# Decoder layer, 128 sequences on one core: the setup spread into the first steps, in order of first use

## The chip, the cores and the metric

One core of a Trainium2 chip runs the whole kernel. The time is device time in microseconds for one execution; a change of under 0.3% (3 us) is about what a measurement of this kernel cannot tell from none. Five instruction queues matter: TensorE (PE, with its weight loads PEld), VectorE (DVE), ScalarE (ACT), GpSimd (POOL) and SyncE (SP), which issues every DMA of this kernel. Engines meet only in semaphores.

## The reference

`x` is 128 sequences of 64 positions by 128 features, f32; `ctx` has the same shape. The layer is

```python
x = x + attn(layernorm(x))          # 16 heads of 64, rotary embedding on q and k, causal softmax
x = x + xattn(layernorm(x), ctx)    # 16 heads of 8, biases on q, k, v and out
x = x + clip(layernorm(x) @ sign(W).T * scale + bias, -100, 100)
```

## The kernel before, in words

Two sequences make a tile of 128 rows, so there are 64 tiles (`NT`). The work on one tile is cut into small operations, each with a stage number, and every engine runs `step(s)` again and again: in step `s`, an operation of stage `k` works on tile `s + 1 - k`. Within a step each engine has a fixed order of operations, written out by hand; a wait on a semaphore stands ahead of each. So up to ten tiles are in flight, and an engine that waits holds up all that stands behind it in its order. Steps 1 to 11 are straight-line code, steps 12 to 61 a loop that holds two steps, and steps 62 to 72 straight-line code again (`run`). In front of these, the kernel before has steps -1 and 0 mixed with its setup.

PSUM is three double banks (`slot`) and two banks (`bank`), each shared by several operations in turn. `read_out` gives the semaphore that says that the previous holder was read. For the first tiles this matters: slot 1 is held by V, then Q, then the transposed probabilities, then the attention output; slot 2 by K and the cross scores.

The path of tile 0 is: load `x_in`, statistics (DVE L687, L721), inverse root (POOL L769, L771), `shift` and `xn` (ACT L543, L564), transpose (PE L421), copies `xnT` and `xnT_hi` (ACT L577, L578), the projections Q and K (PE L342, 16 half matmuls for each of the two, in f32), the rotary products `q_sin`, `q_cos`, `k_sin`, `k_cos` (DVE L640). The halves of each head are swapped by four DMAs from SBUF to SBUF (`q_swap`, `k_swap`, L285 and L286) and added on POOL (`qT` L781, `kT` L798). Then PE makes V (L348 to L350; in the kernel's order V of tile n stands ahead of Q and K of tile n+1), the masks and scores (L357, L367), DVE `pmax` and `shifted` (L663, L672), ACT `exps` (L581) and the copy `v` (L584), and so on through the output projection (L383), the cross attention (L434 to L400) and the feed-forward layer.

The setup before: 

- SP issues, in this order, `x_in` of tile 0, the identity, `w_k`, four pieces of the rotary tables, `w_q`, `w_v`, the mask and `x_in` of tile 1. Then it waits until all three large weights have landed (L326), issues 13 further loads (`rest_loads`, L328: `w_o`, the cross attention's and the feed-forward layer's), and comes to its step 0 and the load of `x_in` for tile 2.
- PE transposes the rotary tables (L520), and then waits for tile 0.
- ACT copies the tables (L620, L621), copies `w_v` rounded into `wv_hi` (L624, after `w_v` has landed), makes bfloat16 copies of identity and mask, and runs its step 0, which begins with tile 0's `shift` (it needs `nmean` from DVE). Then it waits for all 13 loads and runs step 1.
- DVE subtracts `wv_lo` (L755), takes the statistics of tile 0 (its step 0), waits for all 13 loads, prepares `fw` and `cbk_j` (L758 to L761), and then runs step 1, where `nmean` of tile 0 stands (L681).
- POOL waits for all 13 loads ahead of its step 1.

Of the kernel before, what the change touches and what calls it, by code (L numbers as in the profile page):

```python
# [14 lines left out]
P = 128  # L15
D = 128
# [16 lines left out]
def decoder_layer(nc, x, ctx_t, w_q, w_k, w_v_in, w_o, c_wq, c_wk, c_wv, c_wo, c_bq, c_bk, c_bv,  # L33
# [6 lines left out]
    with ExitStack() as ctx:  # L40
# [3 lines left out]
        def sem(name):  # L44
# [137 lines left out]
        d_to_mv, g_to_clip, s_to_q, s_to_k, s_to_c = map(  # L182
            sem, ["d_to_mv", "g_to_clip", "s_to_q", "s_to_k", "s_to_c"])
# [25 lines left out]
        def run(eng, body):  # L209
            for s in range(1, LOOP_FROM):  # L210
# [9 lines left out]
        in_slot0 = [(7, a_cpT), (7, a_coT), (3, d_sub)]  # L220
        c_probs_t_psum = c_attend_psum = scores_psum = slot[0]
        V, Q, PROBS_T, ATTEND = range(4)
        in_slot1 = [(3, a_v), (2, d_q), (4, a_pT), (4, a_oT)]
        v_psum = q_psum = probs_t_psum = attend_psum = slot[1]
        K, C_SCORES = range(2)
        in_slot2 = [(2, d_k), (5, d_csub)]
        k_psum = c_scores_psum = slot[2]
        X2_T, OUT, FFN, X1_T, C_Q = range(5)
        in_bank0 = [(9, a_x2T), (5, d_x1), (9, a_f), (5, a_x1T), (5, a_cq)]
        x2_psum = out_psum = ffn_psum = x1_psum = c_q_psum = bank[0]  # L230
        X_T, C_K, C_V, C_OUT = range(4)
        in_bank1 = [(2, a_xT), (5, a_ck), (6, a_cv), (7, d_x2)]
        x_psum = c_k_psum = c_v_psum = c_out_psum = bank[1]

        def read_out(held, me, s):
# [6 lines left out]
            return rope_ready, 1  # L242
# [27 lines left out]
        def _(sp):  # L270
            sp.dma_start(x_in[0][:], x[0:P, :]).then_inc(x_loaded[0], 16)
            sp.dma_start(ident[:], ident_in).then_inc(ident_loaded, 16)
            sp.dma_start(w_qk[1][:], w_k).then_inc(w_in[1], 16)
# [3 lines left out]
            sp.dma_start(w_qk[0][:], w_q).then_inc(w_in[0], 16)  # L277
# [10 lines left out]
            def step(s):  # L288
                tx = Tile(s.base, s.off + 2)
                t2, t3, t5, t10 = (s.tile(stage) for stage in (2, 3, 5, 10))  # L290
# [13 lines left out]
                if t2.exists():  # L304
                    sp.wait_ge(d_qsin, t2.n + 1)
                    if t2.exists(1):
                        sp.wait_ge(g_q, t2.n)
                    sp.sem_inc(s_to_q)
                    swap(q_swap, q_sin, q_swapped)
                if t10.exists():  # L310
                    if not t10.looped:
                        sp.wait_ge(g_y, t10.n + 1)
                    sp.dma_start(out[bass.ds(t10.n * P, P), :], y[t10.par][:]).then_inc(y_stored[t10.par], 16)
                if t3.exists():
                    if not t3.looped:
# [19 lines left out]
        def _(pe):  # L335
# [74 lines left out]
            def step(s):  # L410
                t2, t3, t4, t5, t6, t7, t9 = (s.tile(stage) for stage in (2, 3, 4, 5, 6, 7, 9))
                if t9.exists():
                    if not t9.looped:
                        pe.wait_ge(*read_out(in_bank0, X2_T, s))
                    pe.wait_ge(a_xn[2], t9.n + 1)
                    transpose(x2_psum[:, 0:P], x2n[:], ident[:]).then_inc(t_x2T, 1)  # L416
                if t2.exists():
                    pe.wait_ge(*read_out(in_bank1, X_T, s))
                    if not t2.looped:
                        pe.wait_ge(a_xn[0], t2.n + 1)  # L420
                    transpose(x_psum[:, 0:P], xn[:], ident[:]).then_inc(t_xT, 1)  # L421
                if t3.exists():
                    pe.wait_ge(*read_out(in_slot1, V, s))
                    if not t3.looped:
                        pe.wait_ge(g_xlo, t3.n + 1)
                    if not t3.exists(1):
                        pe.wait_ge(dve_setup, 1)
                    projection(v_psum, t3).then_inc(t_v, 1)
                if t5.exists():
                    pe.wait_ge(*read_out(in_bank1, C_K, s))  # L430
                    if not t5.exists(1):
                        pe.wait_ge(rest_in, ALL_REST)
                    pe.wait_ge(ctx_loaded[t5.par], t5.landed)
                    mm(c_k_psum[:, 0:P], cwk[:], ctxT[t5.par][:], start=True, stop=True).then_inc(t_ck, 1)  # L434
                if t7.exists():
                    pe.wait_ge(*read_out(in_slot0, C_PROBS_T, s))
                    pe.wait_ge(g_cprobs, t7.n + 1)
                    transposes(c_probs_t_psum, cprobs[:].rearrange("p h k -> p (h k)")).then_inc(t_cpT, 1)
                if t5.exists():
                    if not t5.looped:  # L440
                        pe.wait_ge(*read_out(in_bank0, OUT, s))
                    if not t5.exists(1):
                        pe.wait_ge(rest_in, ALL_REST)
                    if not t5.looped:
                        pe.wait_ge(a_oT, t5.n + 1)
                    out_proj(t5).then_inc(t_out, 1)
                if t2.exists():
                    pe.wait_ge(*read_out(in_slot1, Q, s))
                    if not t2.looped:
                        pe.wait_ge(a_xT, t2.n + 1)  # L450
                    if not t2.exists(1):
# [435 lines left out]
```

## Time and profile before

| | us |
|---|---|
| median of 3 runs | 987.17 (986.58 to 988.91) |
| the profiled execution | 987.84 |
| its span in the profile | 986.0 |
| busy in the span: PE, DVE, POOL, ACT | 936.9, 879.4, 805.6, 715.2 |

The profiled execution is 0.67 us above the median, and 1.84 us of it lie outside the span. Busy time of an engine is the time in which one of its instructions ran; a matmul's end is modelled. In a row of the timeline the first number is the start in us from the span's start, the second the time that the row covers, and the bracket at its end is how long the engine stood idle before it and what released it.

### The profile page before, as it was taken

What the parts mean: (1) busy time and instruction counts of PE and PEld (TensorE: products, weight loads), DVE (VectorE), ACT (ScalarE), POOL (GpSimd) and SP (SyncE); (2) the same over time, 40 slices, a digit from 0 to 9 for tenths busy, and PEclk for the clock granted to TensorE, in tenths of its full rate; (3) what the DMA queues carried; (4) which work ended last, traced back from release to release, by engine and by line L of the source; (5) the groups of instructions that cost most, each with busy time, mean ns of one, the idle gap of its engine ahead of it and who ended that gap; (6) DMA issues with size and microseconds to landing.
All of it is one profiled execution on the core that took longest, in us unless ns stands there. A gap on an engine that the chain in (4) does not pass through costs nothing.

```text
span 986.0 us, 45696 instructions
## 1 busy us (share of the span) xinstructions
PE 936.9 (95%) x18882; PEld 846.4 (86%) x18882; DVE 879.4 (89%) x1476; ACT 715.2 (73%) x1542; POOL 805.6 (82%) x967
## 2 busy tenths in 40 slices
PE   1799999999999999999999999999999999999975
PEld 1788888899899899989989998999999899989863
DVE  1789999989999999999999999999999999999862
ACT  2167777778778777877787787778778777877773
POOL 1567888888898889888888988898898889888764
PEclk9899999999999999999999999999999999999996
DMA  3444334334333433443343334334343433433300
GB/s 121 102 100 101 88 82 99 88 80 101 89 92 86 106 81 86 100 95 89 82 106 82 90 94 100 86 80 106 85 93 88 106 80 84 102 93 88 86 16 15
DMA packets 64403, 87.45 MB, mean 89 GB/s; under 512 B 13536, under 2 KB 47456, under 8 KB 64352
## 3 DMA queue, kind: packets, MB, share of 16 engines
q1 hardware_dynamic: 64352, 86.73, 37.2%
q8 instruction: 38, 0.62, 0.3%
q14 instruction: 13, 0.11, 0.0%
HBM read 15.37 MB, written 4.19 MB: 20 GB/s over the span
## 4 chain that ended last, share of the span: by engine, by line
PE 90%; DMA 2%; SPq 2%; POOL 2%; issue 2%; ACT 1%; DVE 1%; POOLq 0%; ACTq 0%; DVEq 0%
PE slot L342 23%; PE bank L383 11%; PE slot L407 11%; PE slot L391 6%; PE slot L376 6%; PE slot L367 6%; PE slot L400 5%; PE slot L348 3%; PE slot L349 3%; PE slot L350 3%; PE bank L476 3%; PE slot L357 2%; PE bank L416 2%; PE bank L434 2%; PE bank L465 1%
## 5 line engine op out<-in xcount | busy, mean ns | idle before, releaser
L342 PE MATMUL slot<-xnT,w_qk 128*128 128x128 f32 x2048 | 243.7, 278 | 3.6 <-ACT v L584 3.1
L342 PEld LDWEIGHTS slot<-xnT,w_qk 128*128 128x128 f32 x2048 | 238.1, 195 | 4.8 <-ACT v L584 3.9
L823 POOL TENSOR_TENSOR cprobs<-cexps,cinv 128x1024 f32<-128x1024 f32 x64 | 121.8, 1903 | 68.5 <-DVE cinv L660 65.1
L781 POOL TENSOR_TENSOR qT<-q_cos,q_swap 128x1024 f32<-128x1024 f32 x64 | 152.0, 2376 | 9.5 <-DMA q_swap<-q_sin 7.3
L798 POOL TENSOR_TENSOR kT<-k_cos,k_swap 128x1024 f32<-128x1024 f32 x64 | 151.7, 2371 | 0.7 <-DMA k_swap<-k_sin 0.7
L787 POOL TENSOR_TENSOR probs<-exps,pinv 128x1024 f32<-128x1024 f32 x64 | 122.1, 1907 | 12.7 <-DVE pinv L690 12.7
L383 PE MATMUL bank<-wo,oT 128*128 128x128 f32 x1024 | 124.8, 275 | 0.0
L383 PEld LDWEIGHTS bank<-wo,oT 128*128 128x128 f32 x1024 | 119.4, 192 | 0.0
L771 POOL TENSOR_TENSOR rstd<-veps,neg_half 128x1 f32<-128x1 f32 x192 | 105.6, 550 | 15.0
L594 ACT ACTIVATE ck_j<-bank,cbk_j,jmask 128x128 f32<-128x128 f32 x256 | 97.0, 467 | 0.0
L570 ACT COPY oT<-slot 128x1024 f32<-128x1024 f32 x64 | 64.9, 1014 | 34.2 <-PE slot L376 34.2
L640 DVE TENSOR_TENSOR q_sin<-slot,rope_s 128x1024 f32<-128x1024 f32 x64 | 78.3, 1224 | 11.0 <-PE slot L342 7.1
L769 POOL TENSOR_TENSOR veps<-mv,eps 128x1 f32<-128x1 f32 x192 | 36.6, 191 | 58.5 <-DVE mv L707 29.1
L675 DVE TENSOR_REDUCE cmax<-slot 128x16 f32<-128x1024 f32 x64 | 77.6, 1213 | 6.3 <-PE slot L391 6.2
L684 DVE TENSOR_REDUCE psum_<-exps 128x16 f32<-128x1024 f32 x64 | 78.1, 1220 | 5.6 <-ACT exps L581 4.2
L553 ACT COPY pT<-slot 128x1024 f32<-128x1024 f32 x64 | 64.9, 1014 | 24.7 <-PE slot L407 24.7
L663 DVE TENSOR_REDUCE pmax<-slot 128x16 f32<-128x1024 f32 x64 | 78.1, 1220 | 4.6 <-PE slot L367 4.2
L640 DVE TENSOR_TENSOR k_sin<-slot,rope_s 128x1024 f32<-128x1024 f32 x64 | 77.7, 1214 | 0.5 <-PE slot L342 0.3
L640 DVE TENSOR_TENSOR k_cos<-slot,rope_c 128x1024 f32<-128x1024 f32 x64 | 77.6, 1213 | 0.3 <-POOL kT L798 0.3
L672 DVE TENSOR_TENSOR shifted<-slot,pmax 128x1024 f32<-128x1024 f32 x64 | 77.7, 1214 | 0.1
L751 DVE TENSOR_REDUCE csum<-cexps 128x16 f32<-128x1024 f32 x64 | 77.4, 1209 | 0.4 <-ACT cexps L599 0.4
L640 DVE TENSOR_TENSOR q_cos<-slot,rope_c 128x1024 f32<-128x1024 f32 x64 | 77.7, 1214 | 0.0
(92 smaller groups left out, 2287.3 us busy)
## 6 DMA issues: line engine op xcount, KB each, us to landing
q_swap<-q_sin SPq DMA_DIRECT2D x256, 128.0 KB, 2.4
k_swap<-k_sin SPq DMA_DIRECT2D x256, 128.0 KB, 2.3
x_in<-in_x SPq DMA_DIRECT2D x64, 64.0 KB, 1.7
x_res<-in_x SPq DMA_DIRECT2D x64, 64.0 KB, 1.9
ctxT<-in_ctx_t SPq DMA_DIRECT2D x64, 64.0 KB, 1.8
out_y<-y SPq DMA_DIRECT2D x64, 64.0 KB, 1.8
w_qk<-in_w_k SPq DMA_DIRECT2D x1, 512.0 KB, 3.9
w_qk<-in_w_q SPq DMA_DIRECT2D x1, 512.0 KB, 3.8
```

The lines of the kernel that those rows point to most:

```text
L342: last = mm(cols, w[:, pair * P:(pair + 1) * P], xT[:], start=True, stop=True)
L383: last = mm(out_psum[:, 0:D], oT[t.par][:, pair, :], wo[:, pair, :], start=pair == 0, stop=pair == PAIRS - 1)
L407: last = transpose(to, squares_of, ident[:])
L594: last = nc.scalar.activation(ck_j[:, j, :], c_k_psum[:, 0:P], ACT.Identity, bias=cbk_j[:, j:j + 1], scale=jmask[:, j:j + 1])
L640: return tt(by_head(dst[:], SEQ), by_head(psum[:], SEQ), table[:].unsqueeze(1).broadcast_to([P, H, SEQ]), ALU.mult)
L663: reduce(pmax[:], by_head(scores_psum[:], SEQ), AX_X, ALU.max).then_inc(d_max, 1)
L684: reduce(psum_[:], exps[:], AX_X, ALU.add).then_inc(d_sum, 1)
L771: tt(rstd[k][:], veps[k][:], neg_half[:], ALU.pow).then_inc(g_rstd[k], 1)
L781: tt(qT[:], q_cos[:], q_swap[:], ALU.add).then_inc(g_q, 1)
L787: tt(probs[:], exps[:], for_heads(pinv, SEQ), ALU.mult).then_inc(g_probs, 1)
L798: tt(kT[:], k_cos[:], k_swap[:], ALU.add).then_inc(g_k, 1)
L823: tt(cprobs[:], cexps[:], for_heads(cinv, SEQ), ALU.mult).then_inc(g_cprobs, 1)
```

## The change

All of the setup goes into the steps. `run` starts at step -1 on every engine and the two separate calls are gone. Each setup operation stands in the step, and at the place in the engine's order, of the first tile that needs it. To let that be written, the stages are renumbered for each engine (PE's by 2, ACT's and DVE's by 1, POOL's and SP's not). Within an engine the sequence of operations over the tiles is the same as before; but the loop of PE now begins two tiles later in that sequence, and the loops of ACT and DVE one tile later.

What changes place:

- SP: `w_q` is issued in third place and `w_k` after the rotary tables; `x_in` of tile 1 goes ahead of `w_v`. The 13 further loads follow the mask with no wait for the large weights. In the steps, `x_in` moves from the end of a step to the next step's second place, behind the load of `ctxT`. That load gets a wait on `t_cv` in the loop too, where it had none. Five `sem_inc` on semaphores that nobody waits for are added to SP's step.
- PE: the transposes of the rotary tables come after the transpose of tile 0.
- ACT: the copies of the tables are gone; `wv_hi` and the bfloat16 copies follow `xnT` of tile 0. No wait for the 13 loads.
- DVE: the copies of the tables come here, behind `nmean` of tile 0; `wv_lo` comes behind `q_cos` of tile 0; `fw` and `cbk_j` and the wait for the 13 loads come behind `pmax` of tile 0.
- POOL: no wait for the 13 loads.

```diff
         @block.sync
             sp.dma_start(ident[:], ident_in).then_inc(ident_loaded, 16)
-            sp.dma_start(w_qk[1][:], w_k).then_inc(w_in[1], 16)
+            sp.dma_start(w_qk[0][:], w_q).then_inc(w_in[0], 16)
...
-            sp.dma_start(w_qk[0][:], w_q).then_inc(w_in[0], 16)
+            sp.dma_start(w_qk[1][:], w_k).then_inc(w_in[1], 16)
+            sp.dma_start(x_in[1][:], x[P:2 * P, :]).then_inc(x_loaded[1], 16)
             sp.dma_start(w_v[:], w_v_in).then_inc(w_in[2], 16)
...
-                if t5.exists():
-                    if not t5.looped:
-                        if t5.exists(2):
-                            sp.wait_ge(t_cv, t5.n - 1)
+                if t5.exists():
+                    if t5.exists(2):
+                        sp.wait_ge(t_cv, t5.n - 1)
                     sp.sem_inc(s_to_c)
                     sp.dma_start(ctxT[t5.par][:], ctx_t[:, bass.ds(t5.n * P, P)]).then_inc(ctx_loaded[t5.par], 16)
+                if t0.exists() and t0.exists(2):
+                    if t0.exists(2):
+                        sp.wait_ge(a_xn[0], t0.n - 1)
+                    sp.sem_inc(s_to_ldx)
+                    sp.dma_start(x_in[t0.par][:], x[bass.ds(t0.n * P, P), :]).then_inc(x_loaded[t0.par], 16)
...
-                if tx.exists():
-                    if tx.exists(2):
-                        sp.wait_ge(a_xn[0], tx.n - 1)
-                    sp.dma_start(x_in[tx.par][:], x[bass.ds(tx.n * P, P), :]).then_inc(x_loaded[tx.par], 16)
-
-            step(Step(-1))
-            for i in range(3):
-                sp.wait_ge(w_in[i], 16)
+
             for dst, src in rest_loads:
                 sp.dma_start(dst, src).then_inc(rest_in, 16)
-            step(Step(0))
             run(sp, step)
...
         @block.tensor
+                if t0.exists():
...
                     transpose(x_psum[:, 0:P], xn[:], ident[:]).then_inc(t_xT, 1)
+                    if not t0.exists(1):
+                        pe.wait_ge(rope_loaded, 4 * 16)
+                        for table in range(2):
+                            last = transpose(bank[0][:, table * SEQ:(table + 1) * SEQ],
+                                             rope_raw[:, table, :, :].rearrange("p a d -> p (a d)"), ident[0:SEQ, 0:SEQ])
+                        last.then_inc(rope_turned, 1)
...
         @block.scalar
                     copy(xnT_hi[t0.par][:], x_psum[:, 0:P]).then_inc(a_xT, 1)
+                    if not t0.exists(1):
+                        act.wait_ge(w_in[2], 16)
+                        copy(wv_hi[:], w_v[:]).then_inc(act_setup, 1)
+                        act.wait_ge(mask_loaded, 16)
+                        act.wait_ge(ident_loaded, 16)
+                        copy(ident_bf[:], ident[:])
+                        copy(mask_bf[:], mask[:]).then_inc(act_setup, 1)
...
-            step(Step(0))
-            act.wait_ge(rest_in, ALL_REST)
             run(act, step)
...
         @block.vector
                     reduce(pmax[:], by_head(scores_psum[:], SEQ), AX_X, ALU.max).then_inc(d_max, 1)
+                    if not t4.exists(1):
+                        dve.wait_ge(rest_in, ALL_REST)
+                        ts(fw[:], fw_raw[:], 0.0, 2.0, ALU.is_ge, ALU.mult).then_inc(fw_doubled, 1)
+                        tt(cbk_j[:], cbk[:].broadcast_to([P, GROUP]), jmask[:], ALU.mult).then_inc(cbk_ready, 1)
+                        dve.wait_ge(fw_doubled, 1)
+                        nc.vector.scalar_tensor_tensor(fw[:], fw[:], 1.0, fscale[:], ALU.subtract, ALU.mult).then_inc(dve_setup, 1)
...
                     reduce(nmean[0][:], mv[0][:, 0:1], AX_X, ALU.add, negate=True).then_inc(d_nm[0], 1)
+                    if not t1.exists(1):
+                        dve.wait_ge(rope_turned, 1)
+                        nc.vector.tensor_copy(rope_c[:], bank[0][:, 0:SEQ])
+                        nc.vector.tensor_copy(rope_s[:], bank[0][:, SEQ:2 * SEQ]).then_inc(rope_ready, 1)
...
                     times(q_cos, q_psum, rope_c).then_inc(d_q, 1)
+                    if not t2.exists(1):
+                        dve.wait_ge(act_setup, 1)
+                        tt(wv_lo[:], w_v[:], wv_hi[:].bitcast(F32), ALU.subtract).then_inc(dve_setup, 1)
```

## Rows read from the trace of the kernel before

**Rows 1.** Busy time by window: stretch, length, each engine, granted clock, DMA share, GB/s.
```profile
38.00:40.00 2.00, 2.00 (x20) 1.59 (x13) 1.55 (x2) 0.43 (x2) 1.45 (x1) 0.50 0.60 130
...
150.00:950.00 800.00, 793.79 (x16383) 721.38 (x16371) 754.88 (x1270) 615.66 (x1328) 694.79 (x828) 1.00 0.38 90
```

**Rows 2.** Who waited for whom, 20 to 100 us: total, times, longest.
```profile
PE bank L421 <- ACT xn L564: 13.4, 1, 13.4
```

**Rows 3.** The chain that ended last: start, length, what.
```profile
0.73 0.39 SPq L271
...
5.27 4.50 DMA w_v<-in_w_v
9.85 0.33 SPq L328
...
15.44 3.18 DMA jmask<-in_groups
...
42.94 5.47 PE slot L342 x32
...
120.99 3.87 DMA ctxT<-in_ctx_t
```

**Rows 4.** Timeline of setup and tile 0's first operations, 6 to 20 us.
```profile
6.41 0.45 PE L520 MATMUL bank<-ident,rope_raw 64*128 64x64 f32 x2 [6.41 <-DMA rope_raw<-in_rope]
...
10.87 1.23 DVE L755 TENSOR_TENSOR wv_lo<-w_v,wv_hi 128x1024 fp32r<-128x1024 f32 x1 [10.87 <-ACT wv_hi L624]
...
12.01 0.29 DVE L687 BATCH_NORM_STATS2 stats<-x_in 128x6 f32<-128x128 f32 x1
...
13.04 0.56 POOL L771 TENSOR_TENSOR rstd<-veps,neg_half 128x1 f32<-128x1 f32 x1
...
18.90 0.29 DVE L761 SCALAR_TENSOR_TENSOR fw<-fw,fscale 128x128 f32<-128x128 f32 x1
```

**Rows 5.** Timeline of tiles 0 and 1, 21 to 41 us.
```profile
21.27 6.45 PE L342 MATMUL slot<-xnT,w_qk 128*128 128x128 f32 x32 [0.57 <-ACT xnT_hi L578]
...
21.92 0.29 DVE L687 BATCH_NORM_STATS2 stats<-x_in 128x6 f32<-128x128 f32 x1 [1.92 <-DMA x_in<-in_x]
...
25.06 1.22 DVE L640 TENSOR_TENSOR q_sin<-slot,rope_s 128x1024 f32<-128x1024 f32 x1 [2.49 <-PE slot L342]
...
27.76 1.23 DVE L640 TENSOR_TENSOR k_sin<-slot,rope_s 128x1024 f32<-128x1024 f32 x1 [0.34 <-PE slot L342]
...
29.61 0.51 SPq L285 DMA_DIRECT2D k_swap<-k_sin  x1
...
30.33 3.84 PE L342 MATMUL slot<-xnT,w_qk 128*128 128x128 f32 x32 [1.10 <-ACT v L584]
...
36.47 0.41 PE L357 MATMUL slot<-mask_bf,ident_bf 64*64 64x512 bf16 x4 [2.30 <-POOL kT L798]
...
38.40 0.77 PE L348 MATMUL slot<-wv_hi,xnT_hi 128*128 128x512 f32 x1
38.41 1.22 DVE L663 TENSOR_REDUCE pmax<-slot 128x16 f32<-128x1024 f32 x1 [0.94 <-PE slot L367]
...
40.59 0.39 PE L350 MATMUL slot<-wv_hi,xnT_lo 128*128 128x512 f32 x1
```

**Rows 6.** DMA issues of the page: transfer, count, KB, median us to landing.
```profile
x_in<-in_x SPq DMA_DIRECT2D x64, 64.0 KB, 1.7
```

**Rows 7.** Two entries of PE's waits, 60 to 950 us: total, times, longest.
```profile
PE bank L434 <- DMA ctxT<-in_ctx_t: 1.6, 3, 0.9
PE slot L391 <- issue: 1.6, 2, 1.4
```

**Rows 8.** Timeline of one step in the loop.
```profile
505.87 2.37 POOL L798 TENSOR_TENSOR kT<-k_cos,k_swap 128x1024 f32<-128x1024 f32 x1
...
515.27 0.59 SPq L286 DMA_DIRECT2D k_swap<-k_sin  x1
...
520.19 2.38 POOL L798 TENSOR_TENSOR kT<-k_cos,k_swap 128x1024 f32<-128x1024 f32 x1
```

More of the change, by code:

```diff
@@ L207, in tile, with run @@
                 return Tile(self.base, self.off + 1 - stage)
-        def run(eng, body):
-            for s in range(1, LOOP_FROM):
+        def run(eng, body, first=-1):
+            for s in range(first, LOOP_FROM):
                 body(Step(s))
@@ new lines, in step @@
+                if t1.exists():
+                    pe.wait_ge(*read_out(in_slot1, V, s))
+                    if not t1.looped:
+                        pe.wait_ge(g_xlo, t1.n + 1)
+                    if not t1.exists(1):
+                        pe.wait_ge(dve_setup, 1)
+                    projection(v_psum, t1).then_inc(t_v, 1)
+                if t3.exists():
+                    pe.wait_ge(*read_out(in_bank1, C_K, s))
+                    if not t3.exists(1):
+                        pe.wait_ge(rest_in, ALL_REST)
+                    pe.wait_ge(ctx_loaded[t3.par], t3.landed)
+                    mm(c_k_psum[:, 0:P], cwk[:], ctxT[t3.par][:], start=True, stop=True).then_inc(t_ck, 1)
@@ L557, in step @@
-                if t8.exists():
-                    if not t8.looped:
-                        act.wait_ge(d_nm[2], t8.n + 1)
-                    act.wait_ge(g_rstd[2], t8.n + 1)
-                    nc.scalar.activation(shift[2][:], nmean[2][:], ACT.Identity, scale=rstd[2][:]).then_inc(a_nb[2], 1)
-                if t1.exists():
-                    act.wait_ge(a_nb[0], t1.n + 1)
-                    nc.scalar.activation(xn[:], x_in[t1.par][:], ACT.Identity, bias=shift[0][:], scale=rstd[0][:]).then_inc(a_xn[0], 1)
@@ L585, in step @@
-                if t6.exists():
-                    act.wait_ge(t_cpT, t6.n + 1)
-                    copy(wide(cpT), c_probs_t_psum[:]).then_inc(a_cpT, 1)
-                if t4.exists():
-                    if not t4.looped:
-                        act.wait_ge(t_ck, t4.n + 1)
-                    if not t4.exists(1):
+                    act.wait_ge(t_cq, t4.n + 1)
+                    nc.scalar.activation(cqT[:], c_q_psum[:, 0:P], ACT.Identity, bias=cbq[:]).then_inc(a_cq, 1)
+                if t7.exists():
+                    if not t7.looped:
+                        act.wait_ge(d_nm[2], t7.n + 1)
+                    act.wait_ge(g_rstd[2], t7.n + 1)
+                    nc.scalar.activation(shift[2][:], nmean[2][:], ACT.Identity, scale=rstd[2][:]).then_inc(a_nb[2], 1)
@@ new lines, in step @@
+                if t0.exists():
+                    act.wait_ge(a_nb[0], t0.n + 1)
+                    nc.scalar.activation(xn[:], x_in[t0.par][:], ACT.Identity, bias=shift[0][:], scale=rstd[0][:]).then_inc(a_xn[0], 1)
+                if t7.exists():
+                    act.wait_ge(a_nb[2], t7.n + 1)
+                    nc.scalar.activation(x2n[:], x2[t7.par][:], ACT.Identity, bias=shift[2][:], scale=rstd[2][:]).then_inc(a_xn[2], 1)
+                if t3.exists():
+                    act.wait_ge(t_o, t3.n + 1)
+                    copy(oT[t3.par][:].rearrange("p r (b q) -> p b r q", b=NB),
+                         attend_psum[:].rearrange("p (b r q) -> p b r q", b=NB, q=SEQ)).then_inc(a_oT, 1)
@@ new lines, in step @@
+                if t2.exists():
+                    act.wait_ge(d_sub, t2.n + 1)
+                    nc.scalar.activation(exps[:], shifted[:], ACT.Exp, scale=float(HD) ** -0.5).then_inc(a_exp, 1)
+                if t1.exists():
+                    act.wait_ge(t_v, t1.n + 1)
+                    copy(v[t1.par][:], v_psum[:]).then_inc(a_v, 1)
+                if t5.exists():
+                    act.wait_ge(t_cpT, t5.n + 1)
+                    copy(wide(cpT), c_probs_t_psum[:]).then_inc(a_cpT, 1)
@@ new lines, in step @@
+                if t4.exists():
+                    dve.wait_ge(a_exp, t4.n + 1)
+                    reduce(psum_[:], exps[:], AX_X, ALU.add).then_inc(d_sum, 1)
+                if t0.exists():
+                    dve.wait_ge(x_loaded[t0.par], t0.landed)
+                    nc.vector.bn_stats(stats[0][:], x_in[t0.par][:]).then_inc(d_stats[0], 1)
+                if t4.exists():
+                    dve.wait_ge(d_sum, t4.n + 1)
+                    nc.vector.reciprocal(pinv[:], psum_[:]).then_inc(d_inv, 1)
```

451 lines of the change are left out of this document (197 added, 254 removed).

## The prediction

> **What bounds the kernel now.** I looked first at the busy time by window, to see in which stretches PE has room. From 150 to 950 us PE is busy 793.79 of 800 us, DVE 754.88 [rows 1], and the same instruction comes again 520.19 - 505.87 = 14.32 us later, step after step [rows 8]. The loop is PE's own sequence, and this change leaves it as it is. So what can be won lies before PE is full: a microsecond by which PE's stream starts earlier comes off the end, unless a later stall eats it. The waits from 20 to 100 us put one entry far above the rest: PE idles 13.4 us for `xn` of tile 0 [rows 2]. The chain that ended last and the timeline show what that is. `xn` needs `shift`, `shift` needs DVE's `nmean`, and `nmean` stands behind DVE's wait for the 13 further loads. The first of these is issued at 9.85, when `w_v` has landed (5.27 + 4.50), the others (15.44 - 9.85) / 12 = 0.47 apart, and the last lands 3.18 after its issue, at 18.6 [rows 3]. Then come `fw`, `nmean`, `xn`, the transpose, and Q at 21.27 [rows 4, 5]. Tile 0 waits for weights that only its later stages use.
>
> **The new time of Q of tile 0.** `x_in` is issued first, at 0.73 [rows 3]; such a load takes 1.7 [rows 6], and I put it at 2.6. From the start of the statistics to the end of `rstd` are 13.04 + 0.56 - 12.01 = 1.6, with `nmean` beside the root; from `fw`'s end (19.19) to Q, by way of `nmean` and `xn`, are 2.1 [rows 4, 5]. That makes 6.3. But the rotary transposes now stand between the transpose of tile 0 and Q. The tables landed at 6.41 and stay in the same place of the queue; the two transposes take 0.45 [rows 4]: Q starts at **6.9**. `w_q`, now third in the queue (at about 1.6), has landed by then even if it takes the 4.5 of `w_v` [rows 3]. That is 14.4 us earlier. With 6.45 for the 32 half matmuls [rows 5], Q and K of tile 0 end at 13.35. DVE's copies of the tables lie beside them.
>
> **What is late next.** DVE's order, unchanged, puts the statistics of tile 2 ahead of `q_sin` of tile 0. Before, that cost nothing: they ran at 21.92, and `q_sin` waited for PE until 25.06 [rows 5]. Now SP must issue all 13 loads before it reaches `x_in` of tile 2. SP comes to `w_v` at 5.27 plus one issue (`x_in` of tile 1 goes ahead), then the mask, so the first of the 13 goes at 5.27 + 3 x 0.47 = 6.7 in place of 9.85, and `x_in` of tile 2 13 x 0.47 = 6.1 later, at 12.8. It lands 1.7 [rows 6] to 3.18 later, as the last of the 13 did, which is just ahead of it [rows 3]: 14.5 to 16.0. I take 15.9, since the queue in front is that of the 13. Statistics and aggregation are 0.7 (from 12.01 to 13.04 lie these two and POOL's first small operation [rows 4]), so `q_sin` of tile 0 starts at 16.6 against 25.06: of 14.4 us, 8.5 are left.
>
> `wv_lo`, 1.23 us [rows 4], was in the shadow of the loads; now it stands on DVE between `q_cos` and `k_sin` of tile 0. The two products take 1.22 each and overlap a little [rows 5]; `wv_lo` starts at 18.9 and ends at 20.1, and `k_sin` starts then, against 27.76: 7.6 left. Two things hang on this.
> - K's swap. `k_sin` ends at 21.4, when SP has issued the four swaps of Q (from 17.9, 0.5 to 0.6 each) and `x_in` of tile 3. `k_swap` goes at 21.4 against 29.61. From there to the masks and scores are 36.47 - 29.61 = 6.9 [rows 5]: they could start at 28.3.
> - V of tile 0 needs `wv_lo`. It starts at 20.15, on a PE that has been idle since 13.35 but for one transpose.
>
> **PE's clock.** Before, PE idled 2.3 us ahead of the masks at 36.47 [rows 5], and from 38 to 40 us the granted clock was 0.50, the lower of the two levels, 1.2 of 2.4 GHz [rows 1]. V of tile 1 took 40.59 + 0.39 - 38.40 = 2.6 there, and the 32 half matmuls of tile 2 took 5.47 after it, against 3.84 for those of tile 1 at 30.33 [rows 3, 5]. After a pause about three times as long I take the same slow pair for tile 0's V and tile 1's Q and K. V: 20.15 to 22.75. The pause for the copy `v` is 1.10 [rows 5], so Q of tile 1 starts at 23.85 and K ends at 29.3. The scores come then, 7.1 earlier than before, and not at 28.3. DVE's two K products of tile 1 follow K's end, 1.22 each, so `pmax` of tile 0, behind them, starts at 31.8 against 38.41 [rows 5]: **6.6** left.
>
> The Trainium skill ("TensorE: Matmul & The Clock Gate", Part 1: The HAM clock gate) says that the array's clock is halved after the array has been idle and comes back after sustained work. By that rule V of tile 0 meets the lower level and the sum is the forecast below; were the rule not to bite here, the sum would be the first rival's.
>
> **`fw` and `cbk_j`** now stand between `pmax` and `shifted` of tile 0. From the landing of the last load, 18.62, to `fw`'s end, 19.19, is 0.55 [rows 3, 4], with nothing beside it: `exps`, the copy `v` of tile 1 behind it on ACT, and PE's Q of tile 2 all wait. 6.05 are left at Q of tile 2, which was at 42.94 [rows 3]. The wait for the 13 loads costs nothing there; the last has landed by 16. From here on PE is close to full, and the rest keeps its distance.
>
> **The load of `ctxT`.** PE waited for it in three places, 1.6 us in all, 0.9 at most [rows 7]. One of these loads was issued at 120.99, directly behind `x_in` and its wait for `xn`, and took 3.87 [rows 3]. Now `ctxT` goes ahead of `x_in`, earlier by at least an issue, 0.5. That takes 0.5 off the longest and the whole of the other two: 1.2. If other steps meet the slow landing, it is nothing; both ends stay in the range.
>
> **SP's additions in the loop.** The new wait on `t_cv` asks for a product that stands in PE's step before the masks, one step back, and SP has by then waited for that step's `q_sin`; it never holds. Then five `sem_inc` and the later `x_in`: the last `k_swap` of a step is issued at 515.27, `kT` starts at 520.19 [rows 8]; with 2.4 to land (21.4 to 28.3 above holds the same stretch) 2.5 us are spare. The trace shows no `sem_inc` as a row: it costs between nothing and 0.07, the distance between two issues that already have more than nothing between them (0.47 apart, 0.39 long [rows 3]). I take nothing. The bfloat16 copies on ACT lie inside its wait for PE. The loops begin elsewhere in the sequence with as many iterations; PE's stall of 1.4 [rows 7], which lies at its loop's entry, I expect again.
>
> **Sum.** 6.05 + 1.2 = 7.25. The profiled execution, 987.84 with a span of 986.0 and 1.84 outside it, would become 980.6. The median of before is 0.67 lower, so the forecast is 987.17 - 7.25 = **979.9**.
>
> **The rivals.**
> 1. *The clock stays high* through V of tile 0 and Q and K of tile 1. V ends at 21.65 (1.5 at the high level, half a slow V and some overlap), Q and K run from 22.8 to 26.6, the scores wait for `kT` at 28.3, and `pmax` comes 8.1 earlier, as `k_swap` does. 8.1 - 0.55 + 1.2 = 8.75: 978.4. If tile 2's Q and K find it high too (5.47 - 3.84 = 1.6) and `x_in` of tile 2 lands after 1.7 (1.4 less), it is 11.8: 975.4. For it: V and Q of tile 1 ran fast at 30.33. Against: the slow stretch after a shorter pause [rows 1]. Chance 0.30, the forecast's 0.50.
> 2. *The gain is given back.* If every issue takes 0.6, as those of the swaps do [rows 5], `x_in` of tile 2 is 1.7 later. With tile 2's Q and K wholly slow (another 1.0), `ctxT` no better (1.2) and a stall of 1.4 [rows 7] at two further engines' loop entries, now that these lie apart, 7.25 becomes 0.6: 986.6, within 0.3%. Two of the four suffice for 3 us less, so the near part of it is in the forecast's range. Chance 0.13.
> 3. *Slower: the loop.* It is decided by `k_swap`: if SP's waits and increments, or `ctxT` and `x_in` both ahead of it, delay it by more than the spare 2.5 us [rows 8], every step is longer by the excess. From 7.25 / 52 = 0.14 per step the gain is gone; from 0.2 the kernel is slower by 3; at 0.3 it is 987.2 - 7.25 + 15.6 = 995.5. Nothing in the rows comes near such a delay. Chance 0.07.
>
> **Numbers.** 0.3% (3 us) is about what a measurement of this kernel can tell. Faster: 0.50 + 0.30 = 0.80; within: 0.13; slower: 0.07. The forecast's own range is 977 to 983 (`x_in` 1.4 earlier or 1.7 later, `ctxT` nothing). The range for 8 in 10 reaches past the first rival's end and stops where the second begins: 974.5 to 984.5.
>
> **What would show it.** Right: Q of tile 0 at 6.9; DVE idle for `x_in` until about 15.9, PE idle beside it; V of tile 0 at 20.2; the first scores at 29.3 (28.3 with the clock high); a step still of 14.32; PE's waits for `ctxT` nearly gone. Wrong: Q of tile 0 held by its weights, `x_in` of tile 2 at 13 or at 18, another steady step, or new stalls of PE at the ends of the loops.

## The result and the profile after

| | median, us | executions | ratio to before, 95% interval |
|---|---|---|---|
| before | 987.17 | 985.47 to 989.69 | |
| changed | 980.55 | 978.04 to 981.44 | 0.9923 (0.9900 to 0.9946) |
| changed, measured once more | 981.12 | 979.90 to 983.64 | 0.9923 (0.9910 to 0.9937) |

The change makes the kernel 6.6 us faster by the medians, 7.6 by the ratio; 979.9 was forecast. Two executions of the same changed kernel were profiled. I call them the first (978.04, the fastest of its five, span 976.2) and the second (983.64, the slowest of its five, span 981.8). Both are needed to read this result. In the changed kernel the line of the projections Q and K is L341, that of V L347 to L349, of the masks L356, of the statistics L691, and SP's load of `x_in` L300.

The first execution, timeline of setup and tile 0 (start, length, idle before and releaser as before):

```profile
3.53 0.56 POOL L769 TENSOR_TENSOR rstd<-veps,neg_half 128x1 f32<-128x1 f32 x1
4.17 1.28 ACT L541 ACT_TABLE_LOAD   x1 [4.17 <-POOL rstd L769]
5.47 0.30 ACT L541 ACTIVATE shift<-nmean,rstd 128x1 f32<-128x1 f32 x1
...
6.81 0.47 PE L424 MATMUL bank<-ident,rope_raw 64*128 64x64 f32 x2
...
7.45 6.49 PE L341 MATMUL slot<-xnT,w_qk 128*128 128x128 f32 x32 [0.17 <-issue]
...
12.94 0.34 SPq L300 DMA_DIRECT2D x_in<-in_x  x1
...
15.92 0.29 DVE L691 BATCH_NORM_STATS2 stats<-x_in 128x6 f32<-128x128 f32 x1 [6.28 <-DMA x_in<-in_x]
...
16.49 1.23 DVE L634 TENSOR_TENSOR q_sin<-slot,rope_s 128x1024 f32<-128x1024 f32 x1
...
18.76 1.22 DVE L755 TENSOR_TENSOR wv_lo<-w_v,wv_hi 128x1024 fp32r<-128x1024 f32 x1
...
20.12 0.76 PE L347 MATMUL slot<-wv_hi,xnT_hi 128*128 128x512 f32 x1 [6.08 <-DVE wv_lo L755]
```

Read it against [rows 4, 5]. Q of tile 0 moved from 21.27 to 7.45, but `q_sin`, its reader, only from 25.06 to 16.49, because DVE stands idle for 6.28 us until `x_in` of tile 2 has landed; and PE then idles 6.08 for `wv_lo`. The next rows, first execution, go on to tile 2:

```profile
24.12 3.84 PE L341 MATMUL slot<-xnT,w_qk 128*128 128x128 f32 x32 [1.10 <-ACT v L589]
...
28.09 0.41 PE L356 MATMUL slot<-mask_bf,ident_bf 64*64 64x512 bf16 x4
...
30.75 1.21 DVE L657 TENSOR_REDUCE pmax<-slot 128x16 f32<-128x1024 f32 x1
31.88 0.21 DVE L660 TENSOR_SCALAR fw<-fw_raw 128x128 f32<-128x128 f32 x1
...
32.34 1.22 DVE L672 TENSOR_TENSOR shifted<-slot,pmax 128x1024 f32<-128x1024 f32 x1
...
35.60 6.10 PE L341 MATMUL slot<-xnT,w_qk 128*128 128x128 f32 x32 [4.51 <-ACT v L589]
...
42.85 0.41 PE L356 MATMUL slot<-mask_bf,ident_bf 64*64 64x512 bf16 x4
```

The same places of the second execution:

```profile
24.07 6.22 PE L341 MATMUL slot<-xnT,w_qk 128*128 128x128 f32 x32 [1.10 <-ACT v L589]
...
30.21 0.41 PE L356 MATMUL slot<-mask_bf,ident_bf 64*64 64x512 bf16 x4
...
32.59 1.22 DVE L657 TENSOR_REDUCE pmax<-slot 128x16 f32<-128x1024 f32 x1
...
37.44 6.35 PE L341 MATMUL slot<-xnT,w_qk 128*128 128x128 f32 x32 [4.23 <-ACT v L589]
...
44.70 0.41 PE L356 MATMUL slot<-mask_bf,ident_bf 64*64 64x512 bf16 x4
```

At 24.1 the two stand at the same place to 0.1 us, although Q and K of tile 0 took 6.49 in the first and 5.95 in the second, so that PE's pause ahead of V began at 14.04 and at 13.58. Then the same 32 instructions take 3.84 in one and 6.22 in the other. The granted clock from 24 to 26 us says why. It is the number behind POOL's: 0.50 in the second execution, shown first, the lower level of 1.2 GHz, and 1.00 in the first:

```profile
24.00:26.00 2.00, 1.93 (x9) 1.93 (x10) 0.00 (x0) 0.70 (x3) 1.17 (x2) 0.50 0.33 74
```

```profile
24.00:26.00 2.00, 1.88 (x16) 1.88 (x17) 0.00 (x0) 0.76 (x3) 1.17 (x2) 1.00 0.33 76
```

By the same view the clock fell between 16 and 18 us in the first (0.62 there) and between 18 and 20 in the second (0.71), and it rose between 22 and 24 in the first (0.67) and only between 28 and 30 in the second (0.73). In five of the six traces that have this pause of 6 us or more (the second execution and experiments 1, 3, 7 and 8) the 32 instructions are slow, 5.83 to 6.44 us; the first execution is the exception.

To see where the lead is kept or lost, take the start of the masks (L357 before, L356 after) of each tile, and subtract:

| masks of tile | before | first | lead | second | lead |
|---|---|---|---|---|---|
| 0 | 36.47 | 28.09 | 8.4 | 30.21 | 6.3 |
| 1 | 49.37 | 42.85 | 6.5 | 44.70 | 4.7 |
| 4 | 90.18 | 82.29 | 7.9 | 84.11 | 6.1 |
| 10 | 178.56 | 169.83 | 8.7 | 173.92 | 4.6 |
| 19 | 309.69 | 300.48 | 9.2 | 305.44 | 4.3 |
| 63 | 939.74 | 930.56 | 9.2 | 935.31 | 4.4 |
| end of span | 986.0 | 976.2 | 9.8 | 981.8 | 4.2 |

From tile 19 on hardly anything happens: a step takes 14.32 to 14.33 us in all three. Most of the lead comes from the first 45 us. Between tiles 1 and 19 every execution meets some stalls of 0.2 to 1.7 us, and not all the same ones (the second has one of 1.66 at 116.21 that the first lacks): PE's waits from 45 to 900 us, first and then second execution, answer to [rows 7]:

```profile
PE slot L375 <- issue: 1.2, 1, 1.2
...
PE bank L439 <- DMA ctxT<-in_ctx_t: 0.3, 1, 0.3
```

```profile
PE slot L375 <- issue: 3.3, 3, 1.7
PE bank L439 <- DMA ctxT<-in_ctx_t: 0.9, 2, 0.5
```

These are 2.7 us of the 3.7 by which the two executions of one kernel drift apart behind tile 1; at tile 1 they were 1.9 apart.

### The profile page after: what moved, and what is told of

It is laid out like the page before. It is cut to its first block, busy times and chain, and to the rows that moved or that the text cites. A ratio compares the mean times of both kernels' runs of the same rounds, so it can differ in the third digit from the quotient of the medians.

```text
span 976.2 us, 45922 instructions
## 1 busy us (share of the span) xinstructions
PE 935.2 (96%) x18882; PEld 846.6 (87%) x18882; DVE 879.3 (90%) x1478; ACT 714.8 (73%) x1540; POOL 805.9 (83%) x967
## 4 chain that ended last, share of the span: by engine, by line
PE 91%; issue 2%; DVE 2%; SPq 2%; POOL 1%; ACT 1%; DMA 1%; POOLq 0%; DVEq 0%; ACTq 0%
PE slot L341 22%; PE bank L382 12%; PE slot L406 11%; PE slot L390 7%; PE slot L375 6%; PE slot L366 6%; PE slot L399 5%; PE slot L347 3%; PE slot L348 3%; PE slot L349 3%; PE bank L481 2%; PE slot L356 2%; PE bank L415 2%; PE bank L439 1%; PE bank L470 1%
## 5 line engine op out<-in xcount | busy, mean ns | idle before, releaser
L341 PE MATMUL slot<-xnT,w_qk 128*128 128x128 f32 x2048 | 244.4, 279 | 5.8 <-ACT v L589 5.6
L341 PEld LDWEIGHTS slot<-xnT,w_qk 128*128 128x128 f32 x2048 | 238.8, 195 | 7.1 <-ACT v L589 6.8
L614 ACT COPY f_raw<-bank 128x128 f32<-128x128 f32 x64 | 17.0, 266 | 86.5 <-PE bank L470 86.5
```

Source lines behind the costliest of these rows:

```text
L341: last = mm(cols, w[:, pair * P:(pair + 1) * P], xT[:], start=True, stop=True)
```

## The experiments

All were timed beside the kernel before, on one chip in each group of four, and the chip differs from group to group. Ratios are to before; between groups they are what can be compared.

**1. The wait for the weights put back.**

```diff
+            for i in range(3):
+                sp.wait_ge(w_in[i], 16)
             for dst, src in rest_loads:
```

> The changed kernel, with SP's wait for the three large weights put back ahead of the 13 further loads. Theory A (the load of x_in for tile 2 decides, through DVE's order): w_v lands at 10.5, 13 issues of 0.47 follow, x_in of tile 2 is issued at 16.6 in place of 12.9, lands at about 19.6, and everything behind it comes 3.7 us later: q_sin of tile 0 at 20.2, V of tile 0 at 23.8, time 984.3. Rival B (the gain comes from the order of ctxT and x_in and from where the loops begin, the start has slack): no change, 980.6.

Measured: 985.42, ratio 0.9984 (0.9971 to 0.9997), 4.9 us above the changed kernel's first median, 4.3 above its second, 6.0 by the ratios. The trace has `x_in` of tile 2 landed at 19.2 and `q_sin` of tile 0 at 19.77:

```profile
19.20 0.29 DVE L693 BATCH_NORM_STATS2 stats<-x_in 128x6 f32<-128x128 f32 x1 [9.55 <-DMA x_in<-in_x]
19.77 1.23 DVE L636 TENSOR_TENSOR q_sin<-slot,rope_s 128x1024 f32<-128x1024 f32 x1
...
33.78 0.41 PE L358 MATMUL slot<-mask_bf,ident_bf 64*64 64x512 bf16 x4
```

The masks of tile 0 come 3.6 later than in the second execution of the changed kernel, which had the low clock at Q and K of tile 1 as this one has (6.44 us). V of tile 0 is at 23.41, where 23.8 was expected. The time is 1.1 above the 984.3 expected. The load that DVE waits for sets the start; rival B falls.

**2. The load put ahead.**

```diff
+            sp.wait_ge(a_xn[0], 1)
+            sp.sem_inc(s_to_ldx)
+            sp.dma_start(x_in[0][:], x[2 * P:3 * P, :]).then_inc(x_loaded[0], 16)
             for dst, src in rest_loads:
...
-                if t0.exists() and t0.exists(2):
+                if t0.exists() and t0.exists(2) and (t0.looped or t0.n > 2):
```

> The changed kernel, with x_in of tile 2 issued ahead of the 13 further loads. Theory A: DVE no longer waits for it; q_sin of tile 0 follows the first half of PE's 32 matmuls, at 11.3 in place of 16.5; wv_lo ends at 14.8, when K of tile 0 has just ended, so PE has no pause ahead of V and V and Q of tile 1 run at the high clock. The swaps of Q then wait for SP, which issues loads until 13.4: masks of tile 0 at 23.2 in place of 28.1, 4.9 earlier, time 975.7. Rival B (slack): no change, 980.6.

Measured: 975.39, ratio 0.9867 (0.9847 to 0.9888); 5.2 to 5.7 below the changed kernel.

```profile
11.64 1.22 DVE L637 TENSOR_TENSOR q_sin<-slot,rope_s 128x1024 f32<-128x1024 f32 x1
...
15.27 0.48 PE L350 MATMUL slot<-wv_hi,xnT_hi 128*128 128x512 f32 x1 [2.33 <-DVE wv_lo L758]
...
18.02 3.84 PE L344 MATMUL slot<-xnT,w_qk 128*128 128x128 f32 x32 [1.10 <-ACT v L592]
...
23.62 0.41 PE L359 MATMUL slot<-mask_bf,ident_bf 64*64 64x512 bf16 x4 [1.77 <-POOL kT L799]
```

The times of tile 0 are within 0.5 us of the expectation, and V and Q of tile 1 ran at the high clock, but PE had a pause of 2.33 us ahead of V where none was expected. The masks of tile 0 stand 4.5 and 6.6 us ahead of those of the two executions of the changed kernel. Moved either way, this one load moves the end by about what it moves the start. One thing was lost behind it: `fw` took 2.12 us here (from 26.17) in place of 0.21, and Q of tile 2 came 6.8 behind `pmax` in place of 4.85. Experiments 4, 7 and 10 show what that is.

**3. `x_in` back behind the step.**

```diff
-                if t0.exists() and t0.exists(2):
-                    if t0.exists(2):
-                        sp.wait_ge(a_xn[0], t0.n - 1)
-                    sp.sem_inc(s_to_ldx)
-                    sp.dma_start(x_in[t0.par][:], x[bass.ds(t0.n * P, P), :]).then_inc(x_loaded[t0.par], 16)
...
                     sp.dma_start(x_res[t3.par][:], x[bass.ds(t3.n * P, P), :]).then_inc(res_loaded[t3.par], 16)
+                tx = Tile(s.base, s.off + 2)
+                if tx.exists() and tx.exists(2):
+                    sp.wait_ge(a_xn[0], tx.n - 1)
+                    sp.sem_inc(s_to_ldx)
+                    sp.dma_start(x_in[tx.par][:], x[bass.ds(tx.n * P, P), :]).then_inc(x_loaded[tx.par], 16)
```

> The changed kernel, with the load of x_in back at the end of the step, ahead of the next step's ctxT (the wait on t_cv stays). Theory A: PE waits for ctxT again, 1.6 us in place of 0.3, in two or three of the early steps; everything up to the masks of tile 1 is as in the changed kernel; time 981.8. Rival B: the order of these two loads carries most of the gain, 984 or more.

Measured: 982.82, ratio 0.9951 (0.9936 to 0.9965); 1.7 to 2.3 above the changed kernel by medians, 2.8 by ratios, where 1.2 was expected; its interval still touches both of the changed kernel's, by 0.001 and 0.0001. PE waits for `ctxT` in four places again from 60 to 950 us, the stretch of [rows 7]; counted from 45 us it is 2.2 us in five:

```profile
PE bank L439 <- DMA ctxT<-in_ctx_t: 1.6, 4, 0.8
```

So the order of the two loads moves PE's waits for `ctxT` as its term says. It has a part in the gain, of a size that these intervals leave open, and not most of it.

**4. On the kernel before: only the engines' waits for the 13 loads moved.**

```diff
             step(Step(0))
-            act.wait_ge(rest_in, ALL_REST)
...
-            dve.wait_ge(rest_in, ALL_REST)
...
-            pool.wait_ge(rest_in, ALL_REST)
```

DVE's wait and the four operations behind it now follow `pmax` of tile 0.

> The kernel before, with one part of the change: fw and cbk_j and DVE's wait for the 13 loads go behind pmax of tile 0, and ACT and POOL do not wait for them. SP's order and its wait for the large weights stay. Theory A: nmean of tile 0 comes at 12.7 in place of 19.1, Q at 15.6 in place of 21.3, and x_in of tile 2 (issued at 15.9 as soon as the loads are out) lands at 18.9, so q_sin of tile 0 is at 19.6 in place of 25.1: 5.5 us, less 0.55 for fw, 982.2. The largest part of the gain in one edit. Rival B: 986 to 987.

Measured: 983.75, ratio 0.9964 (0.9951 to 0.9978): 3.6 us faster, not 5. The start came as expected: Q of tile 0 at 15.64, `q_sin` at 19.39, masks of tile 0 at 30.82, 5.65 earlier than before. `pmax` of tile 0 is still 6.2 earlier (32.23 for 38.41). Then `fw` takes 1.45 us and not 0.21, because it stands beside POOL's `qT` of tile 1 and ends with it:

```profile
32.36 2.37 POOL L781 TENSOR_TENSOR qT<-q_cos,q_swap 128x1024 f32<-128x1024 f32 x1 [0.60 <-PE slot L367]
...
33.37 1.45 DVE L665 TENSOR_SCALAR fw<-fw_raw 128x128 f32<-128x128 f32 x1
```

`shifted` waits behind it, until 35.06. Q and K of tile 2 start at 38.32, 4.6 earlier than before (42.94 [rows 3]), and take 5.95 for 5.47, and the masks of tile 1 are only 3.8 earlier (45.57). So the 0.55 that the expectation took for `fw` was 1.69 here, and that is the larger part of what is missing from 5.

**5. On the kernel before: only SP's wait taken out.**

```diff
-            for i in range(3):
-                sp.wait_ge(w_in[i], 16)
```

> The kernel before, with SP's wait for the three large weights taken out; nothing else. Theory A: the 13 loads are issued from 6.7 in place of 9.85, the last lands at 15.5, and since nmean of tile 0 waits for it, everything comes 3.1 us earlier: 984.2. Together with the edit of the last run (3.6 us by itself) the two overlap on the same chain. Rival B: SP's wait was hidden, 987.

Measured: 984.97, ratio 0.9971 (0.9959 to 0.9983): 2.9 us by the ratio, 2.6 by the medians. Rival B, here that SP's wait was hidden, falls.

**6. Additional matmuls in PE's pauses, too many.**

```diff
                     if not t1.exists(1):
+                        pe.wait_ge(rope_ready, 1)
+                        for i in range(45):
+                            mm(bank[0][:, 0:P], ident[:], ident[:], start=True, stop=True)
                         pe.wait_ge(dve_setup, 1)
                     projection(v_psum, t1).then_inc(t_v, 1)
+                    if not t1.looped and t1.n == 1:
+                        for i in range(36):
+                            mm(bank[0][:, 0:P], ident[:], ident[:], start=True, stop=True)
```

> The changed kernel, with 45 additional 128x128 matmuls on PE ahead of V of tile 0 and 36 behind V of tile 1, into a PSUM bank that is free then; their results are used by nothing. They fill the two pauses of PE in the start. Theory C (PE's granted clock is a term of the sum: it falls in the pauses, and what comes behind them pays): V of tile 0 takes 1.5 in place of 2.9, Q and K of tile 1 3.84 in every execution and not only in some, Q and K of tile 2 3.84 in place of 6.1: 2.3 us earlier for certain and up to 1.8 more, time 977.3, with a smaller spread. Rival D (the slow matmuls are covered by POOL's kT and the DVE): no change, or slower by the time that the matmuls overrun the pauses.

I had sized it wrongly: each of these f32 matmuls is two instructions. The trace shows the overrun, and behind it the high clock:

```profile
18.81 13.08 PE L434 MATMUL bank<-ident 128*128 128x128 f32 x90 [5.74 <-DVE q_cos L640]
31.64 0.48 PE L347 MATMUL slot<-wv_hi,xnT_hi 128*128 128x512 f32 x1
...
34.39 3.84 PE L341 MATMUL slot<-xnT,w_qk 128*128 128x128 f32 x32 [1.10 <-ACT v L595]
```

V starts 11.5 us later than in the changed kernel. At the high clock a part of that is won back: the masks of tile 0 (38.16) stand 8.0 to 10.1 later. Then the second group of additional matmuls overruns its pause too, and the masks of tile 1 (54.45) stand 9.8 to 11.6 later. The time is 992.14, ratio 1.0044 (1.0025 to 1.0062), 11.0 to 11.6 above the changed kernel, 11.9 by the ratios. It bears on a question it was not made for: what PE is late at tile 1 comes through to the end, with no slack behind it that would absorb it.

**7. `fw` behind `shifted`.** The wait and the operations behind it move down in DVE's step.

```diff
                     reduce(pmax[:], by_head(scores_psum[:], SEQ), AX_X, ALU.max).then_inc(d_max, 1)
-                    if not t4.exists(1):
-                        dve.wait_ge(rest_in, ALL_REST)
...
                     tt(shifted[:], by_head(scores_psum[:], SEQ), for_heads(pmax, SEQ), ALU.subtract).then_inc(d_sub, 1)
+                    if not t4.exists(1):
+                        dve.wait_ge(rest_in, ALL_REST)
```

> The changed kernel, with fw and cbk_j and the wait for the loads behind shifted of tile 0 in place of ahead of it. Theory A: these 0.5 us lie on the path from the scores to Q of tile 2, so it is faster by 0.5: 980.0. Rival: they are hidden, 980.6. The two are near what five rounds can tell apart; the trace tells it by the distance from pmax to Q of tile 2, 4.85 in the changed kernel and 4.3 here.

Measured: 980.95, ratio 0.9940 (0.9917 to 0.9963): not told apart from the changed kernel. From `pmax` to Q of tile 2 it is 4.5 (32.37 to 36.88) in place of 4.85, so 0.35 of 0.5 came off the path; but the operation itself grew:

```profile
34.59 2.35 POOL L779 TENSOR_TENSOR qT<-q_cos,q_swap 128x1024 f32<-128x1024 f32 x1 [5.68 <-DMA q_swap<-q_sin]
34.76 2.26 DVE L669 TENSOR_SCALAR fw<-fw_raw 128x128 f32<-128x128 f32 x1
```

It took 0.21 in the changed kernel. Its place is now beside POOL's `qT`; both end at 37.0.

**8. ACT's function table early.**

```diff
             copy = nc.scalar.copy
+            act.wait_ge(pool_setup, 1)
+            copy(shift[2][:], eps[:])
```

> The changed kernel, with a small copy as ACT's first instruction, so that ACT's function table is loaded at about 0.9 and not, as in the changed kernel, at 4.17 on the path of tile 0. The trace should show shift at 4.2 in place of 5.5 and Q of tile 0 at 6.9 in place of 7.45. Theory A: q_sin of tile 0 waits for x_in of tile 2 all the same, so the time stays, 980.6. Rival B: the 0.55 us come through, 980.0.

The table is loaded at 0.73, `shift` comes at 4.18 and Q of tile 0 at 6.67. The time is 983.48 (979.29 to 984.13), ratio 0.9948 (0.9927 to 0.9968). That is no gain, so rival B falls, but it is not theory A's 980.6 either: the median is 2.4 above that of the changed kernel measured after it, with intervals that overlap by 0.001. PE's pause ahead of V is longer (7.23 for 6.08 and 6.48), and Q and K of tile 1 ran slowly in its profile (5.83), as in most; whether the edit costs something stays open.

**9. The changed kernel again,** with no edit.

> The changed kernel once more, unedited, as the base of the runs beside it: its five first executions lay between 978.0 and 981.4, and its profiled one, 978.0, had Q and K of tile 1 at 3.84 us, where two variants with the same start had 5.9. Theory C (the clock's level in the first 45 us differs from one execution to the next): a median near 981, and a profiled execution that has either 3.84 or 5.9 there, with the masks of tile 0 at 28.1 or 29.9. Rival: the first measurement is the true one, 980.5, and the variants were slowed by their edits.

Measured: 981.12, the second line of the table at the head, and the second execution above. Theory C's other case came up, with Q and K of tile 1 at 6.22 where it named 5.9; the ratio is that of the first measurement.

**10. The additional matmuls, fitted.**

```diff
                 if t1.exists():
+                    if not t1.exists(1):
+                        pe.wait_ge(rope_ready, 1)
+                        for i in range(25):
+                            mm(bank[0][:, 0:P], ident[:], ident[:], start=True, stop=True)
                     pe.wait_ge(*read_out(in_slot1, V, s))
...
                     projection(v_psum, t1).then_inc(t_v, 1)
+                    if not t1.looped and t1.n == 1:
+                        pe.wait_ge(rope_ready, 1)
+                        for i in range(18):
+                            mm(bank[0][:, 0:P], ident[:], ident[:], start=True, stop=True)
```

> As the run with additional matmuls before, but fitted to the pauses: each of these f32 matmuls is two instructions on PE (90 for 45), which overran the pause by 11 us. Now 25 (50 instructions, 5.7 us) ahead of V of tile 0, placed ahead of its waits, and 18 (4.1 us) behind V of tile 1. Theory C: V in 1.5, Q and K of tile 1 in 3.84, of tile 2 in 3.8; masks of tile 1 at 40.5 in place of 42.9 to 44.5; time 977.5. Rival D (covered by kT and DVE): 980.5.

```profile
14.04 5.75 PE L431 MATMUL bank<-ident 128*128 128x128 f32 x50
...
20.25 0.47 PE L347 MATMUL slot<-wv_hi,xnT_hi 128*128 128x512 f32 x1 [0.46 <-DVE wv_lo L763]
...
22.98 3.84 PE L341 MATMUL slot<-xnT,w_qk 128*128 128x128 f32 x32 [1.10 <-ACT v L597]
...
30.74 2.38 POOL L787 TENSOR_TENSOR qT<-q_cos,q_swap 128x1024 f32<-128x1024 f32 x1 [0.67 <-DMA q_swap<-q_sin]
...
31.69 1.51 DVE L668 TENSOR_SCALAR fw<-fw_raw 128x128 f32<-128x128 f32 x1
...
36.70 3.84 PE L341 MATMUL slot<-xnT,w_qk 128*128 128x128 f32 x32 [0.55 <-ACT v L597]
```

The slow stretches are gone. Its four executions lie within 1.2 us (979.14 to 980.33), where those of the changed kernel spread over 3.4 and 3.7; but those of experiment 11, which has a part of these matmuls, spread over 3.4 again. The median, 979.43, lies between theory C's 977.5 and rival D's 980.5. It is 1.7 below that of the changed kernel beside it (0.9 by the ratios), not 3.6; the ratio, 0.9914 (0.9899 to 0.9929), does not tell them apart. The profile shows where the rest went. One `k_swap` issue took 1.53 us, `kT` started at 26.53 and the masks of tile 0 at 29.14: a part was covered by POOL, as rival D has it. Then `fw` met `qT` and took 1.51 in place of 0.21, so that Q of tile 2 came 6.15 behind `pmax` (30.55) in place of 4.85, and the masks of tile 1 stand at 42.23, where 40.5 was expected. I count the clock's effect on these instructions as shown, and its full effect on the time as open.

**11 and 12. What follows from it.** 11 is experiment 2 with `fw` behind `shifted` and 20 additional matmuls behind V of tile 1. 12 adds the early table and issues `x_in` of tile 2 ahead of `w_v`:

```diff
+            sp.wait_ge(a_xn[0], 1)
+            sp.sem_inc(s_to_ldx)
+            sp.dma_start(x_in[0][:], x[2 * P:3 * P, :]).then_inc(x_loaded[0], 16)
             sp.dma_start(w_v[:], w_v_in).then_inc(w_in[2], 16)
```

> The changed kernel with x_in of tile 2 ahead of the 13 loads (975.4 by itself), fw and cbk_j behind shifted, and 20 additional matmuls behind V of tile 1. Theory A and C: 0.5 less for fw and 1.4 less for Q and K of tile 2 at the high clock, 973.5. Rival D: 975.4, nothing beyond the first edit.

> The last one, with ACT's table loaded early and x_in of tile 2 issued ahead of w_v too (SP then waits for xn of tile 0 there, until about 5.1, which it reaches at about 5.7). x_in of tile 2 lands at about 9 in place of 11.05, q_sin of tile 0 follows the first half of PE's matmuls at 10.8 in place of 11.6, V of tile 0 at 14.4 in place of 15.3. Theory A: 0.9 less than the last one, 972.6; here the early table should count, since nothing else holds tile 0. Rival: no change against the last one.

Measured: 11 takes 973.11, ratio 0.9845 (0.9830 to 0.9861), 14 to 15 us faster than before and 7.4 to 8.0 faster than the change. It has the lowest median here, though its interval overlaps those of experiment 2 and of 12. In 11 the matmuls behind V of tile 1 do not fit: `fw` behind `shifted` starts at 27.89, when `qT` is as good as done, takes 0.22 and leaves the copy `v` done at 29.96, but the additional matmuls hold PE, and Q of tile 2 starts only at 32.45. Some 2.4 us of what the place of `fw` gave are spent there; no run tests fewer of them. So 973.5 was met with one term too small and another left out.

12 takes 974.46, ratio 0.9864 (0.9848 to 0.9880), not the 972.6 of theory A: the rival's case came. In 12, Q and V of tile 0 do start earlier (6.80 and 14.14, against 7.51 and 14.71), but the masks of tile 0 stand at 23.64 in both: SP issues the last of the 13 loads at 12.9 in either and comes to Q's and K's swaps when it came before. What had been DVE's wait is now SP's queue.

## Why the prediction came out right, and which steps missed

| step | predicted | first | second |
|---|---|---|---|
| Q of tile 0 | 6.9 | 7.45 | 7.52 |
| statistics of tile 2 (`x_in` landed) | 15.9 | 15.92 | 15.86 |
| `q_sin` of tile 0 | 16.6 | 16.49 | 16.43 |
| V of tile 0 | 20.15 | 20.12 | 20.07 |
| Q of tile 1 | 23.85 | 24.12 | 24.07 |
| its 32 instructions, with K | 5.47 | 3.84 | 6.22 |
| masks of tile 0 | 29.3 | 28.09 | 30.21 |
| `pmax` of tile 0 | 31.8 | 30.75 | 32.59 |
| Q of tile 2 | 36.9 | 35.60 | 37.44 |

- **What is late next** held: the statistics of tile 2, ahead of `q_sin` in DVE's order, took 5.2 of the 13.8 us that Q of tile 0 gained (21.27 to 7.45 against 25.06 to 16.49; predicted were 5.9 of 14.4). Experiments 1 and 2 move this load both ways and the end follows.
- **The time of Q of tile 0** missed one term: 7.45 in place of 6.9. I took 1.98 from `shift` to Q out of a kernel in which ACT had loaded its function table at 0.73, ahead of everything. With the two copies gone from ACT's head, its first function is `shift`, and the load of 1.28 us stands between `rstd` and `shift` of tile 0. The landing of the rotary tables covered 0.5 of it (without it Q is at 6.67, experiment 8). It cost nothing, because `q_sin` waited for something later, and experiment 8 shows that taking it away gains nothing. The Trainium skill ("ScalarE: Activation LUTs", What ACT_TABLE_LOAD costs) measures 1283 ns for the load; this trace agrees, with 1.28.
- **PE's clock.** Forecast and first rival differed in this, and both occur. V was slow in both executions (2.9, with 2.6 predicted); Q and K of tile 1 were slow in one and fast in the other. The forecast lies between the two at the masks and at Q of tile 2. I had held this for a question with one answer per kernel, and it has one per execution. The term was mis-sized in each single one: 5.47 was put in, 3.84 and 6.22 came. Q and K of tile 2 were left at their old 5.47 and took 6.10 and 6.35: from Q of tile 2 to the masks of tile 1 the lead shrinks by 0.8 in both.
- **The term `fw`, 0.55**, measured 0.46 (31.88 to 32.34), on the path. That was luck: the sum took `fw` to cost the same wherever it stands, and in experiments 2, 4 and 10, where POOL's `qT` ran beside it, these operations took 2.4, 1.7 and 1.8. In the changed kernel `qT` started only at 33.19.
- **The term `ctxT`, 1.2**: PE's waits for it went from 1.6 to 0.3 and 0.9, a gain of 1.3 and 0.7. Experiment 3 prices the order at 1.7 to 2.8, with intervals that leave the size open.
- **SP's additions** (four `sem_inc`, not the five counted ahead of the result: seven stand in SP's step for three before) are nothing: the 44 steps from tile 16 to tile 60 take 630.2 us before and 630.3 in the first execution (masks at 266.73 and 896.90, and at 257.50 and 887.81). The third rival does not show.
- **The second rival** in its four parts: the issues of the 13 loads stayed 0.47 apart, and at the entry of the loops (tiles 11 to 13) the first execution loses 1.7 us and the second 2.6 against 1.4 before. But the lead grows by 2.2 between tiles 1 and 10 in the one execution and not in the other, and by the end they are 5.6 apart, 3.7 of it after tile 1. The sum had no term for that.

Altogether 6.05 was predicted for the lead at Q of tile 2; the two executions have 7.3 and 5.5. The mechanism is the one predicted: the start of tile 0, DVE's wait for `x_in` of tile 2, then `wv_lo` and V. That the time came within 0.7 us of 979.9 is in part luck. The profiled executions lie on both sides of the forecast, at 978.04 and 983.64, and the errors of the single terms, with the stalls behind tile 1 that had none, cancel in the median.

## What to carry to other kernels

Before moving a setup ahead, follow the first item's path and then ask what stands in front of its reader, in the reader's own order: here an unchanged place in DVE's step kept 5.2 of 13.8 us, and one load moved ahead of 13 others gave 5 back. A microsecond of PE's start is about a microsecond of the end when the loop is PE's own; an unintended delay of 10 to 12 at tile 1 showed it as well as any gain. A setup operation moved onto a path can cost more there than it did alone: look at what the other engines do beside it (`fw`, 0.21 alone, 1.5 to 2.3 beside `qT`). When the edit leaves pauses on PE, price what follows at both levels of the clock and compare medians of several executions, since one profile shows one of the cases.

## What the runs showed of the hardware

- The granted clock behind a pause is not fixed by the program. After pauses of 6.08 and 6.48 us that ended within 0.05 us of each other (they began at 14.04 and 13.58), 32 equal instructions took 3.84 and 6.22 us, with a granted clock of 1.00 and 0.50 from 24 to 26 us. With PE kept busy through the pause (experiment 10) they took 3.84.
- ACT's function table is loaded for its first function, but not always behind that function's waits. Here it loads at 4.17 for 1.28 us, after `rstd` had come. In the kernel before it loads at 0.73, although the first function there waits for PE until 6.89, and at 0.73 in experiment 8 too. The first function has two waits ahead of it here and one in the other two; whether that decides it, no run tests.
- A DVE operation of 128x128 f32 with one tensor operand (`fw`) took 0.21 to 0.23 us by itself. Beside POOL's addition of 128x1024 (`qT`) it took 1.45, 1.51, 2.12 and 2.26 (experiments 4, 10, 2 and 7), and each time it ended 0.1 us behind that. In experiments 11 and 12, where it started 0.1 before `qT` ended, it took 0.22. The Trainium skill ("VectorE: DVE Perf Modes", Mode 2×_2P — use both read ports for one tensor) says that such an operation can use both read ports of the engine. That it waited for POOL to give up one of them would fit; the runs show the waiting and not its cause.
- Single DMA issues on SP took 1.5 to 2.2 us in place of 0.59. In the two executions of the changed kernel the longest of them lie in the same step (a swap of Q at 153.36 for 2.06 us, at 157.03 for 2.17), and PE's wait for `ctxT` follows 7 us later in both (0.33 at 160.29, 0.48 at 164.38); a long issue at 114.20 (2.04) stands in the first alone.
